# Thirteen selected tables instead of twelve, and a rewritten order of work in a DLRM tower

### What does this kernel compute?

```python
e = stack([tbl_f[ids[:, f]] for f in range(26)], axis=1)      # (512, 26, 128); tables of 1000 to 125000 rows
T = concatenate([r_dense[:, None, :], e], axis=1)             # 27 features a sample
Z = einsum('bnd,bmd->bnm', T, T); z = Z[:, triu_indices(27, k=1)]   # 351 pairs
h = relu(concatenate([z, r_dense], 1) @ W_top1 + b_top1)      # (479, 512)
h = relu(h @ W_top2 + b_top2)                                 # (512, 256)
y = h @ W_top3                                                # (512, 1)
```

### What does the change do?

A thirteenth table is selected: 118 chunks in place of 108, 13 gathers a tile (52), row groups of 4, 4, 4 and 1. At the start two ids are spread instead of four, and two keep-warm products instead of four stand behind them; the third and fourth ids are spread after table 0. The memset of `featT`'s padding moves on DVE from the start to behind the last one-hots. The product batches and `dense` of the second pair change place, the last selection step is followed by one row group fewer, and layer 2 takes its output halves one after the other within the second half of its units. Two of three late `keep_warm` steps are cut.

```diff
-SELECTED_COUNT = 12
+SELECTED_COUNT = 13
-WARM_UP_PRODUCTS = 5, 4
+WARM_UP_PRODUCTS = 5, 2
...
-    order = [("keep_warm", WARM_UP_PRODUCTS[0])] + [("spread_ids", k) for k in range(SPREAD_BANKS)]
+    order = [("keep_warm", WARM_UP_PRODUCTS[0])] + [("spread_ids", k) for k in range(AHEAD)]
...
-        if SPREAD_BANKS <= k + 3 < SELECTED_COUNT:
-            order.append(("spread_ids", k + 3))
+        if k == 1:
+            order.append(("spread_ids", AHEAD))
+        if 1 <= k < SELECTED_COUNT - AHEAD:
+            order.append(("spread_ids", k + AHEAD))
...
-        P0[1], ("select_late", 1), row,
+        P0[1], ("select_late", 1),
...
-        P2[0], ("pack_act", 1), ("pairsT", 1),
-        P2[1], ("layer1", 0),
-        P2[2], P2[3], ("pack", 2),
-        P3[0], ("pack_act", 2), P3[1], ("pairsT", 2),
-        P3[2], P3[3], ("pack", 3), ("pack_act", 3), ("layer2", 0), ("dense", 1),
-        ("pairsT", 3), ("scores", 0), ("layer1", 1), ("keep_warm", 3), ("layer2", 1), ("keep_warm", 2), ("scores", 1),
+        P2[0], ("pack_act", 1), P2[1], ("pairsT", 1),
+        P2[2], ("layer1", 0),
+        P2[3], ("pack", 2),
+        P3[0], ("pack_act", 2), P3[1], ("dense", 1), ("pairsT", 2),
+        P3[2], P3[3], ("pack", 3), ("pack_act", 3), ("layer2", 0),
+        ("pairsT", 3), ("scores", 0), ("layer1", 1), ("layer2", 1), ("keep_warm", 1), ("scores", 1),
...
-            nc.vector.memset(featT[:].rearrange("p t g b s -> p (t g b) s")[:, :, FEATURES:SLOTS], 0.0
-                             ).then_inc(padding_set, 1)
...
+                    if n == SELECTED_COUNT - 1:
+                        nc.vector.memset(featT[:].rearrange("p t g b s -> p (t g b) s")[:, :, FEATURES:SLOTS], 0.0
+                                         ).then_inc(padding_set, 1)
...
-                        pe.wait_ge(h1_high, BANKS1 * n + g + 1)
-                        for u in units:
-                            for o in range(N2):
+                        for o in range(N2):
+                            pe.wait_ge(h1_high, BANKS1 * n + g + 1)
+                            for u in units:
...
-                        pe.wait_ge(h1_low, BANKS1 * n + g + 1)
-                        for o in range(N2):
-                            for u in units:
-                                last = nc.tensor.matmul(hidden2(o), w2_h[:, u, P * o:P * (o + 1)], h1T_l[:, u, :],
...
                             if g == BANKS1 - 1:
+                                pe.wait_ge(h1_low, BANKS1 * (n + 1))
+                                for u in range(N1):
+                                    last = nc.tensor.matmul(hidden2(o), w2_h[:, u, P * o:P * (o + 1)], h1T_l[:, u, :],
```

More of the change, by code:

```diff
@@ L725, in _ @@
                                                      start=(u == 0 and w is w2_h), stop=False)
-                        pe.wait_ge(h1_low, BANKS1 * n + g + 1)
-                        for o in range(N2):
-                            for u in units:
-                                last = nc.tensor.matmul(hidden2(o), w2_h[:, u, P * o:P * (o + 1)], h1T_l[:, u, :],
-                                                        start=False, stop=(u == N1 - 1))
                             if g == BANKS1 - 1:
+                                pe.wait_ge(h1_low, BANKS1 * (n + 1))
+                                for u in range(N1):
+                                    last = nc.tensor.matmul(hidden2(o), w2_h[:, u, P * o:P * (o + 1)], h1T_l[:, u, :],
+                                                            start=False, stop=(u == N1 - 1))
                                 last.then_inc(h2_summed, 1)
```

### What does the profiler show before the change?

How to read it: one execution, slowest core, us unless ns; L and a number is a source line. 1 busy time by engine, 2 the same in 40 slices (tenths; PEclk the granted TensorE clock), 3 DMA queues, 4 the chain that set the end, 5 groups by cost and what they waited for, 6 DMA issues and landing times. The chain is left out here.

```text
span 136.1 us, 2673 instructions
## 1 busy us (share of the span) xinstructions
PE 118.9 (87%) x1008; PEld 96.7 (71%) x1008; DVE 85.1 (62%) x211; ACT 70.5 (52%) x133; POOL 64.8 (48%) x63
## 2 busy tenths in 40 slices
PE   5799999999999999999944529995993998799994
PEld 5474678767778778888942319774893998797991
DVE  4499829956889999999205005285608529982221
ACT  3490458589596947653551008438826336752212
POOL 3978878477848887887777725550000000000000
PEclk9999999999999999999998555698569999999999
DMA  3951899999666476437221210200000000000000
GB/s 102 287 143 39 207 238 234 208 209 214 128 194 199 91 205 197 110 126 193 58 58 45 57 39 19 58 24 19 0 0 5 2 5 0 5 0 0 5 0 0
DMA packets 5098, 12.67 MB, mean 93 GB/s; under 512 B 2039, under 2 KB 2166, under 8 KB 5086
## 3 DMA queue, kind: packets, MB, share of 16 engines
q1 hardware_dynamic: 2996, 8.46, 24.3%
q0 software_dynamic: 1792, 3.67, 11.7%
q10 hardware_dynamic: 298, 0.37, 0.8%
HBM read 12.50 MB, written 0.00 MB: 92 GB/s over the span
## 5 line engine op out<-in xcount | busy, mean ns | idle before, releaser
L373 POOL DMA_INDIRECT rows<-tbl,idx_sb x56 | 64.0, 1143 | 25.8 <-issue 10.1
L617 PE MATMUL sums<-onehot,table_h 125*128 125x512 f32 (+1 forms) x105 | 41.0, 394 | 0.0
L499 DVE TENSOR_SCALAR onehot<-ids_rel 125x512 fp32r<-125x512 f32 x108 | 38.6, 427 | 2.1 <-ACT ids_rel L411 1.7
L619 PE MATMUL sums<-onehot,table_l 125*128 125x512 f32 (+1 forms) x105 | 39.6, 381 | 0.0
L662 PE MATMUL gram<-featT 128*64 128x52 f32 x512 | 20.1, 235 | 4.2 <-issue 4.1
L617 PEld LDWEIGHTS sums<-onehot,table_h 125*128 125x128 f32 x105 | 19.7, 188 | 5.6 <-issue 1.9
L432 ACT COPY featT<-sums 128x512 f32<-128x512 f32 (+1 forms) x12 | 12.6, 1053 | 20.8 <-PE sums L619 17.5
L662 PEld LDWEIGHTS gram<-featT 128*64 128x64 f32 x512 | 18.3, 150 | 6.9 <-issue 6.8
L619 PEld LDWEIGHTS sums<-onehot,table_l 125*128 125x128 f32 x105 | 19.7, 188 | 3.7 <-issue 0.2
L385 DVE COPY products<-gram 32x208 f32<-32x208 f32 x32 | 12.0, 376 | 14.5 <-remote 7.8
L491 DVE TENSOR_TENSOR table_l<-raw,table_h 125x1280 fp32r<-125x1280 f32 (+2 forms) x12 | 15.8, 1316 | 6.0 <-PE sums L619 4.4
(11 more groups left out here) (66 smaller groups left out, 122.7 us busy)
## 6 DMA issues: line engine op xcount, KB each, us to landing
raw<-tbl SPq DMA_DIRECT2D x6, 560.0 KB
raw<-tbl SPq DMA_DIRECT2D x5, 448.0 KB
raw<-w SPq DMA_DIRECT2D x3, 512.0 KB
rows<-tbl,idx_sb POOLq DMA_INDIRECT x56
raw<-tbl SPq DMA_DIRECT2D x6, 65.0 KB
raw<-tbl ACTq DMA_DIRECT2D x1, 280.0 KB
raw<-tbl SPq DMA_DIRECT2D x5, 52.0 KB
denseT<-dense_t SPq DMA_DIRECT2D x1, 256.0 KB
```

Of the source, the lines that this page charges most:

```text
L373: pool.indirect_dma_start(rows[:, t % 2, s, :], None, tables[f], bass.IndirectOffsetOnAxis(ap=idx_sb[:, t, f:f + 1], axis=0)).then_inc(row ...
L499: nc.vector.tensor_scalar(onehot[0:SELECT_PARTS, n % ONEHOTS, :], ids_rel[0:SELECT_PARTS, k % IDS_BUFFERS, :], float(c), None, ALU.is_equa ...
L617: nc.tensor.matmul(dst, table_h[0:SELECT_PARTS, n % PART_BUFFERS, c, :], hot, start=(c == 0), stop=False)
L619: nc.tensor.matmul(dst, table_l[0:SELECT_PARTS, n % PART_BUFFERS, c, :], hot, start=False, stop=(c == PLACES[n] - 1)).then_inc(chunk_selec ...
```

### How fast was the old version?

| | |
|---|---|
| median of 3 runs | 136.8 us (136.19 to 136.98) |
| profiled execution, its own time | 137.93 us |
| its span, first to last instruction | 136.1 us |
| busy: PE, DVE, ACT, POOL | 118.9, 85.1, 70.5, 64.8 us |
| mean granted TensorE clock | 0.925 |

### Faster or slower?

The changed kernel takes **129.63 us** (median of six runs, 127.0 to 132.46), the kernel before 137.0 in the same series (136.19 to 137.55). That is -7.4 us, where -5.8 was forecast. The forecast for the profiled execution was 132.1.

A forecast was written before the change was run, and what follows sets the result against it. PE was taken to bound the selection, then to be slowed by gathers in flight. Terms -0.9 + 5.1 - 4.2 - 3.6 - 1.4 - 0.8 = -5.8 took 136.8 to 131.0 us; own range 128.5 to 134, eight in ten 126.5 to 137.3.

The forecast's parts named there:

- The start: Before and in the first tables: fewer spreads and warm-up products win time, slow clock and late one-hots take most back; -0.9 us.
- The thirteenth table: In the selection: one more spread and ten more chunks on PE, where nothing hides them; +5.1 us.
- The slow stretch: Around the first batch: it ends with POOL's gathers, so starting the batch later falls into lost time; -4.2 us.
- first rival: The first batch drains in a fixed 12.1 us wherever it starts, so the -4.2 is lost; 135.2 us, chance 0.20.
- The reading by the queue of 64: First batch: its 32 matmuls and 32 weight loads fill TensorE's queue; the trickle is its drain, costing the same anywhere.
- From there to layer 1: From PE free after the first batch to layer 1: fewer waits and gathers, clock stays up; -3.6 us.
- -1.0: Before layer 1: one more batch beside tile 1's packing fills half of PE's 2.06 us wait; -1.0 us.
- To the second layer 1: From layer 1 to the second one: one batch fewer, moved dense covers packing, new wait behind layer 2; -1.4 us.
- The end: After the last layer 1: keep_warm goes and layer 2 by output halves takes one relu off the path; -0.8 us.
- third rival: The slow stretch shrinks with the gathers left beside it, or does not return; 125.5 us, chance 0.10.
- Rivals 2 and 4: Fixed drain with low clock following, 138.1 us, chance 0.13; nothing won at start and packing bound, 135.9 us, chance 0.12.

The follow-up runs named there:

- width 256: Changed kernel with no gather held back for batches and a POOL memset of width 256 ahead of each gather from number 40 on: 126.44 us, ratio 0.931.
- width 512: Changed kernel with no gather held back for batches and a POOL memset of width 512 ahead of each gather from number 40 on: 129.28 us, ratio 0.951.

### Why was the prediction right, step by step?

*The start, -0.9.* This term was wrong. Table 0 begins at 6.31 (forecast 6.3), but DVE waited 3.57 us in table 1, not 2, since ACT's work for table 2 began at 13.91, and PE waited 1.03 where I took 0.8. Table 2 starts at 20.10 instead of 20.52, and by the end of the selection this was lost as well: with the start alone the last product of the selection stands at 68.35, where it was at 67.87, and in the changed kernel at 73.38, where the table alone has 72.98. So the term was worth +0.4 to +0.5 there. Where it was lost behind table 2 isn't known.

*The thirteenth table, +5.1.* Right: with the table alone the selection's last product moved from 67.87 to 72.98. The batch of the changed kernel started at 75.92, 2.3 us later than the 73.6 of the forecast. The start's term accounts for 1.3 of it, and the rest is that ACT got PE's signal at 75.28 only. This didn't cost in the end, because it falls within the stretch, which ends with the gathers.

*The slow stretch, -4.2.* The mechanism holds in what counts: its end is tied to POOL's row of gathers, so time put ahead of it is not paid. The copies started at 82.54 (forecast 81.7, first rival 85.8); the last gather was at 79.98, 1.8 us later than forecast. "PE being slow while gathers are in flight" was too wide, as the spaced kernels show: the gathers have to follow each other at about 1.25 us, and batches beside one per 1.44 to 1.65 us run at full pace. The reading by the queue of 64 of the Trainium skill (TensorE: Matmul & The Clock Gate, table at the top) fits the 64 records at pace in the kernel before; in the changed one 72 came at pace (36 matmuls and 36 weight loads) before the first rest. With the fixed cost that I drew from it the trace disagrees: from the start of the same batch to its copies it took 12.3, 7.4 and 6.6 us before, with the table alone and in the changed kernel, and 1.2 with the gathers held.

*From there to layer 1, -3.6.* 25.1 became 20.3 us (82.54 to 102.80): -4.9. The wait for ACT at 93.98 is gone (0.18 left). The clock at the dense products stayed at 2.4 GHz: the low part was 82 to 89 us only. The wait for pairs was 1.08, as -1.0 had it. Which of the terms gave the 1.3 us more than forecast was not worked out.

*To the second layer 1, -1.4.* 17.8 became 16.6: -1.2. The wait behind layer 2 was 0.74 (forecast 0.75); that for packing went.

*The end, -0.8.* From the end of the last layer 1 (123.81) to the last score product (127.74) it is 3.9 us, before 4.5, forecast 3.7: -0.6.

In the profiled executions the pieces are +0.9 up to the copies, -4.9, -1.2 and -0.6: -5.8, the 136.1 to 130.3 us of the spans. That the sum is the forecast one to a tenth is luck: the copies came 0.9 later than forecast (0), with the gathers, the last two pieces gave 0.4 less, and the stretch to layer 1 gave 1.3 more. The median fell by 1.6 more than forecast, because the executions of the change differ: three of eight had a granted clock of 1.00 and took 127.0 to 127.6, five had 0.973 or 0.974 and took 129.3 to 133.3. For the first three the forecast (131.0) is 3.5 us too high, and their time lies below its own range of 128.5 to 134. They have no profile. The kernel spaced with width 256, profiled at a clock of 1.00 and 126.6 us, had no stretch; that theirs shrank too, as the third rival said (125.5), is a guess. Rivals 2 and 4 are out for the profiled execution: no low clock at the dense products, and the packing waits of 2.06 and 1.20 down to 1.08 and none.

Open is what in the chip ties POOL's gathers to PE's issue and signals. That PE's signals come late is shown: the selection's products were recorded by 73.7 and ACT was released at 75.28. Which path they share isn't, nor is the spacing at which it begins (1.25 to 1.34 us slow when DVE was busy, 1.44 not), nor how many gathers a row needs: before, four from 82.42 on left PE with no rest over 0.22 us, and in the kernel with gathers 40 to 49 spaced the stretch began behind three. Open too is why the five gathers from 75.30 in the kernel with the order alone left PE's issue even and only its signal late.

### What carries over to other kernels?

Where an engine shows "issue" at rest and others wait for "remote" signals of it, look at what another engine issues just then: here the copies that waited for such a signal started 0.8 to 2.5 us behind the end of the last of POOL's back-to-back gathers, wherever PE's work stood. Work moved ahead of a stretch whose end another engine sets was nearly free here (4.6 us of it, with the table alone), and putting the gathers off moves the stretch with them. Spacing the gathers by a further 0.2 to 0.35 us took it away. That evened the times out more than it lowered the best one.

### What did the runs show of the hardware?

- Gathers on POOL, 0.95 us each and one per 1.25 us: PE's issue fell to a group each 0.70 to 0.76 us, and signals of PE's finished work came up to 2.9 us late. With one per 1.44 to 1.65 us neither was seen.
- The low clock (1.2 GHz) came in or behind each stretch: 82 to 89 us after, 73.7 to 87 before. It also came at 94 to 101 us before, behind waits of PE, and with width 512, where there was no stretch, at 79 to 82 us, behind a rest of PE of 2.21 us and one batch. In the kernel with width 256 it came nowhere, though PE rested 2.21 us there as well.
- A memset on POOL beside DVE's compares slows those: 15 one-hots take 5.33 us without, 8.13 with memsets of 128x256, 9.21 with 128x512. The memset of 128x256 takes 0.50 us itself beside them and 0.33 alone, that of 128x512 0.71 and 0.54.
